# Router products carried in the attention's own matmuls, mask and maximum in one instruction, class rows returned through DRAM scratch

### What is the reference?

```python
# x: 128 images of 168 x 168; E = 16 experts, C = 256
h = token_tower(x, ...)                 # per image 16 window rows and one class row, 256 wide
h = concat([cls_tok, h], axis=1)        # 18 rows per image
# row attention, inside an image
n = layernorm(h)                        # (x - m) / sqrt(v + 1e-5)
scores = einsum('bid,bjd->bij', n, n)
attn = softmax(scores, axis=1)
h = h + einsum('bij,bjd->bid', attn, n)
# mixture of experts on layernorm(h): router, top 2 of 16, capacity 2 per image and expert
n2 = layernorm(h)
gate_probs = softmax(n2 @ w_router)     # softmax over the 16 experts
top_k, position, index, buf = dispatch(n2, gate_probs, cap=2)
o = (silu(buf @ w_gate) * (buf @ w_fc)) @ w_proj
h = h + collect(o, index, position, top_k)
```

### What was edited?

- Class rows of lot 0: one DMA writes the 112 rows to their places in `tower_rows`, and after its completion one DMA reads them back into all 16 tiles of `h_rows`. Before, 16 DMAs went straight from SBUF to SBUF. Lot 1 keeps its three small DMAs.
- Router: the 16 columns of the router matrix stand beside the transposed tile `nt_t`, so that the product of normalised rows n with themselves also gives n times router. ScalarE copies these 16 columns into `n_rows` beside n, so that the mix also gives attention times (n times router). ScalarE copies these 16 columns of the mix to `logit`. The tile's own part is n times router times its standard deviation, added on VectorE at the gate. The transposes of `h_rows`, their moves and the separate router products are gone.
- Mask and maximum: one `tensor_tensor_reduce` gives the negated masked products and the negated maximum; the exponential has scale -1.
- The scaling by the reciprocal sum moves from ScalarE to VectorE.
- The second normalisation's `bn_aggr` per tile is replaced for lot 0 by seven instructions over 16 tiles, and for lot 1 made at the end.
- The statistics of lot 1 are found after step 13 instead of before step 16, and the transposes and first products of lot 1 stand in the last steps of lot 0. VectorE does what stands beside a step after the step instead of before it.

```diff
         stack = ctx
         h_rows = sb("h_rows", [P, NT, CW])
-        n_rows = sb("n_rows", [P, NT, C])
-        nt_t = sb("nt_t", [P, 3, 2, R])
-        h_t = sb("h_t", [P, 3, 2, R])
+        n_rows = sb("n_rows", [P, NT, C + E])
+        nt_t = sb("nt_t", [P, 3, 2, R + E])
...
@@ -329,10 +329,17 @@
             def class_back(lot):
                 sp.wait_ge(h_in[lot], 16 * len(LOTS[lot]))
                 sp.wait_ge(pre_v, class_at(lot, 5))
-                for i, t in enumerate(LOTS[lot]):
-                    n = min(TI, class_images(lot)[1] - i * TI)
-                    sp.dma_start(h_rows[TOK - 1:n * TOK:TOK, t, :], cls_rows[lot][i * TI:i * TI + n, :])\
-                        .then_inc(h_in[lot], 16)
+                if lot == 0:
+                    rows0 = scratch_img[0:GI * EARLY, TOK - 1, :]
+                    sp.dma_start(rows0, cls_rows[0][0:GI * EARLY, :]).then_inc(cls_out, 16)
+                    sp.wait_ge(cls_out, 16)
+                    sp.dma_start(h_rows[TOK - 1:R:TOK, 0:LATE, :], rows0.rearrange("(t b) c -> b t c", b=TI))\
+                        .then_inc(h_in[0], 16)
+                else:
+                    for i, t in enumerate(LOTS[1]):
+                        n = min(TI, class_images(1)[1] - i * TI)
+                        sp.dma_start(h_rows[TOK - 1:n * TOK:TOK, t, :], cls_rows[1][i * TI:i * TI + n, :])\
+                            .then_inc(h_in[1], 16)
 
             def rows_back(t):
 
...
@@ -645,41 +652,40 @@
             def rows_move(t):
 
                 act.wait_ge(rows_turned, t + 1)
-                act.activation(nt_t[:, t % 3, :, :], ps[:, t % 2, 0:2 * R], ACT.Copy).then_inc(rows_moved, 1)
+                act.activation(nt_t[:, t % 3, :, 0:R], ps[:, t % 2, 0:2 * R].rearrange("p (m r) -> p m r", m=2), ACT.Copy).then_inc(rows_moved, 1)
 
             def normal(t):
 
-                act.activation(n_rows[0:R, t, :], h_rows[0:R, t, 0:C], ACT.Identity, bias=row_shift[0:R, t:t + 1],
+                act.activation(n_rows[0:R, t, 0:C], h_rows[0:R, t, 0:C], ACT.Identity, bias=row_shift[0:R, t:t + 1],
                                scale=row_rstd[0:R, t:t + 1]).then_inc(rows_normal[1], 1)
 
-            def h_turned_move(t):
-                act.wait_ge(h_turned, t + 1)
-                act.activation(h_t[:, t % 3, :, :], ps[:, 6, 0:2 * R], ACT.Copy).then_inc(h_turned_moved, 1)
+            def route_move(t):
+
+                act.wait_ge(added, t + 1)
+                act.activation(logit[0:R, t, :], ps[0:R, 4 + t % 2, C:C + E], ACT.Copy).then_inc(mix_routed, 1)
 
             def attention(lot, between, end):
                 lo, hi = LOTS[lot][0], LOTS[lot][-1] + 1
-                act.wait_ge(p2v, LOT_KNOWN[lot])
-                for t in range(lo + 1, min(lo + 4, hi), 2):
-                    normal(t)
-                for t in range(lo, lo + 3):
-                    rows_move(t)
+                if lot == 0:
+                    act.wait_ge(p2v, LOT_KNOWN[0])
+                    for t in (1, 3):
+                        normal(t)
+                    for t in range(3):
+                        rows_move(t)
                 for i in range(lo, end):
-                    between(i)
-                    if i % 2 == 0 and i + 5 < hi:
+                    if lot == 0 and i % 2 == 0 and i + 5 < hi:
                         normal(i + 5)
                     if i + 3 < hi:
                         rows_move(i + 3)
-                    if lo < i <= hi:
-                        t = i - 1
-                        act.wait_ge(inverted, t + 1)
-                        act.activation(s_slots[0:R, t % 4, :], s_slots[0:R, t % 4, :], ACT.Copy,
-                                       scale=soft2[0:R, t % 4, 2:3]).then_inc(weighted, 1)
-                    if lot == 0 and i >= ROUTE_FROM:
-                        h_turned_move(2 * (i - ROUTE_FROM) + 1)
+                    if lo + 4 <= i:
+                        route_move(i - 4)
                     if i < hi:
                         act.wait_ge(max_found, i + 1)
-                        act.activation(s_slots[0:R, i % 4, :], s_slots[0:R, i % 4, :], ACT.Exp,
+                        act.activation(n_rows[0:R, i, C:C + E], ps[0:R, 2 + i % 2, R:R + E], ACT.Copy)\
+                            .then_inc(nw_moved, 1)
+                        act.activation(s_slots[0:R, i % 4, :], s_slots[0:R, i % 4, :], ACT.Exp, scale=-1.0,
                                        bias=soft2[0:R, i % 4, 0:1], accum_out=soft2[0:R, i % 4, 1:2]).then_inc(exped, 1)
+                    between(i)
 
             def beside_early(i):
                 if i == 0:
@@ -693,25 +699,27 @@
                         class_ctx_move(1, m)
                 if i == 9:
                     class_agg(1)
-                if i >= ROUTE_FROM:
-                    h_turned_move(2 * (i - ROUTE_FROM))
-
-            def beside_late(i):
-                if i >= LATE + 5:
-                    h_turned_move(i - 5)
-
-            attention(0, beside_early, ROUTE_FROM + LATE // 2)
-            attention(1, beside_late, NT + 5)
+                if i == LATE:
+                    act.wait_ge(p2v, LOT_KNOWN[1])
+                    normal(LATE + 1)
+                    rows_move(LATE)
+                if i == LATE + 1:
+                    rows_move(LATE + 1)
+                if i == LATE + 2:
+                    rows_move(LATE + 2)
+
+            attention(0, beside_early, LATE + 4)
+            attention(1, lambda i: None, NT + 4)
             act.wait_ge(p2v, GATE_MAX)
             act.activation(gt1[0:R, :, :], gt1[0:R, :, :], ACT.Exp).then_inc(gate_exp, 1)
             def normal2(t):
 
                 if t < NT:
-                    act.activation(n_rows[0:R, t, :], h_rows[0:R, t, 0:C], ACT.Identity, bias=row_shift[0:R, t:t + 1],
+                    act.activation(n_rows[0:R, t, 0:C], h_rows[0:R, t, 0:C], ACT.Identity, bias=row_shift[0:R, t:t + 1],
                                    scale=row_rstd[0:R, t:t + 1]).then_inc(n_made, 1)
                 if 1 <= t <= NT:
                     act.wait_ge(n_made, t)
-                    act.activation(n_hi[0:R, t - 1, :], n_rows[0:R, t - 1, :], ACT.Copy).then_inc(hi_rounded, 1)
+                    act.activation(n_hi[0:R, t - 1, :], n_rows[0:R, t - 1, 0:C], ACT.Copy).then_inc(hi_rounded, 1)
 
             for t in range(EARLY_NORMALS):
                 normal2(t)
...
@@ -1081,10 +1089,13 @@
 
             def products(t):
                 pe.wait_ge(rows_moved, t + 1)
+                if t == 0:
+                    pe.wait_ge(router_set, 1)
                 if t >= 2:
-                    pe.wait_ge(sums_masked, t - 1)
+                    pe.wait_ge(max_found, t - 1)
+                    pe.wait_ge(nw_moved, t - 1)
                 for m in range(2):
-                    last = pe.matmul(ps[0:R, 2 + t % 2, 0:R], nt_t[:, t % 3, m, :], nt_t[:, t % 3, m, :],
+                    last = pe.matmul(ps[0:R, 2 + t % 2, 0:R + E], nt_t[:, t % 3, m, 0:R], nt_t[:, t % 3, m, :],
                                      start=(m == 0), stop=(m == 1))
                 last.then_inc(sums_done, 1)
 
@@ -1092,33 +1103,19 @@
                 pe.wait_ge(weighted, t + 1)
                 if t >= 2:
                     pe.wait_ge(added, t - 1)
-                pe.matmul(ps[0:R, 4 + t % 2, 0:C], s_slots[0:R, t % 4, :], n_rows[0:R, t, :],
+                    pe.wait_ge(mix_routed, t - 1)
+                pe.wait_ge(nw_moved, t + 1)
+                pe.matmul(ps[0:R, 4 + t % 2, 0:C + E], s_slots[0:R, t % 4, :], n_rows[0:R, t, :],
                           start=True, stop=True).then_inc(mixed, 1)
 
-            def turn_h(t):
-                pe.wait_ge(added, t + 1)
-                if t >= 1:
-                    pe.wait_ge(h_turned_moved, t)
-                for m in range(2):
-                    last = pe.transpose(ps[:, 6, R * m:R * m + R], h_rows[0:R, t, P * m:P * m + P], ident[0:R, 0:R])
-                last.then_inc(h_turned, 1)
-
-            def route(t):
-
-                pe.wait_ge(h_turned_moved, t + 1)
-                for m in range(2):
-                    last = pe.matmul(ps[0:R, 7, E * t:E * t + E], h_t[:, t % 3, m, :], router[:, m, :],
-                                     start=(m == 0), stop=(m == 1))
-                last.then_inc(logits_done, 1)
-
-            def attention(lot, begin, close, end):
+            def attention(lot, close, end):
                 lo, hi = LOTS[lot][0], LOTS[lot][-1] + 1
-                for t in range(lo, lo + 3):
-                    turn_rows(t)
-                for t in range(lo, lo + 2):
-                    products(t)
+                if lot == 0:
+                    for t in range(3):
+                        turn_rows(t)
+                    for t in range(2):
+                        products(t)
                 for i in range(lo, end):
-                    begin(i)
                     if i + 3 < hi:
                         turn_rows(i + 3)
                     if i + 2 < hi:
```

(155 more changed lines are left out.)

### Where does the old version spend its time?

How to read it: one execution, slowest core, us unless ns; L and a number is a source line. 1 busy time by engine, 2 the same in 40 slices (tenths; PEclk the granted TensorE clock), 3 DMA queues, 4 the chain that set the end, 5 groups by cost and what they waited for, 6 DMA issues and landing times.

```text
span 769.8 us, 15674 instructions
## 1 busy us (share of the span) xinstructions
PE 698.0 (91%) x5439; PEld 651.8 (85%) x5439; DVE 487.7 (63%) x1597; ACT 374.9 (49%) x785; POOL 225.2 (29%) x154
## 2 busy tenths in 40 slices
PE   3988999999999999999999999999984688379998
PEld 3887999999999999999999999999873566268877
DVE  4757576675767667576766757676772663862156
ACT  3234445455454555545555554544432553674443
POOL 2022424352442445334254433424002201350000
PEclk9999999999999999999999999999997895679999
DMA  9640315042131404314041331400120037000012
GB/s 293 188 143 1 110 48 151 12 138 86 62 104 44 149 20 128 101 47 114 34 149 36 113 102 47 133 18 8 31 87 12 25 108 222 0 1 1 0 42 83
DMA packets 45779, 61.43 MB, mean 80 GB/s; under 512 B 3040, under 2 KB 43184, under 8 KB 45744
## 3 DMA queue, kind: packets, MB, share of 16 engines
q1 hardware_dynamic: 44560, 59.70, 25.9%
q10 hardware_dynamic: 1184, 1.27, 0.5%
HBM read 56.09 MB, written 4.74 MB: 79 GB/s over the span
## 4 chain that ended last, share of the span: by engine, by line
PE 85%; DVE 8%; ACT 3%; SPq 1%; issue 1%; DMA 1%; POOL 0%; ACTq 0%; DVEq 0%
PE ps L760 33%; PE ps L917 9%; PE ps L947 8%; PE ps L909 4%; PE ps L1196 4%; PE ps L799 3%; PE ps L823 2%; PE ps L1239 2%; PE ps L786 2%; PE ps L812 2%; PE ps L1208 2%; PE ps L834 2%; PE ps L1110 1%; SPq L334 1%; PE ps L1087 1%
## 5 line engine op out<-in xcount | busy, mean ns | idle before, releaser
L439 POOL TENSOR_TENSOR x_lo<-x_raw,x_hi 128x1512 fp32r<-128x1512 f32 (+1 forms) x43 | 149.7, 3482 | 332.7 <-DVE patch L1449 146.0
L760 PE MATMUL ps<-x_hi,w_hi 128*128 128x378 f32 (+3 forms) x480 | 171.9, 358 | 15.1 <-DVE x_lo L1294 13.4
L760 PE MATMUL ps<-x_hi,w_lo 128*128 128x378 f32 (+3 forms) x480 | 167.0, 348 | 0.0
L760 PE MATMUL ps<-x_lo,w_hi 128*128 128x378 f32 (+3 forms) x480 | 166.2, 346 | 0.0
L760 PEld LDWEIGHTS ps<-x_hi,w_hi 128*128 128x128 f32 (+1 forms) x480 | 92.3, 192 | 16.2 <-issue 14.0
L1545 DVE BATCH_NORM_STATS2 stats<-tok 126x6 f32<-126x256 f32 x160 | 63.1, 419 | 50.6 <-ACT tok L568 50.6
L760 PEld LDWEIGHTS ps<-x_lo,w_hi 128*128 128x128 f32 (+1 forms) x480 | 92.4, 192 | 1.0
L760 PEld LDWEIGHTS ps<-x_hi,w_lo 128*128 128x128 f32 (+1 forms) x480 | 92.0, 192 | 0.7
L512 ACT ACTIVATE pe_t<-ps 128x378 f32<-128x378 f32 (+1 forms) x96 | 46.7, 487 | 85.5 <-PE ps L760 85.5
L917 PE MATMUL ps<-qk,pe_t 128*126 128x112 f32 x640 | 82.4, 271 | 0.0
L947 PE MATMUL ps<-spread,tok 126*128 126x112 f32 (+1 forms) x640 | 76.4, 273 | 2.2 <-DVE spread L1603 2.2
(11 more groups left out here) (277 smaller groups left out, 1197.9 us busy)
## 6 DMA issues: line engine op xcount, KB each, us to landing
x_raw<-in_x SPq DMA_DIRECT2D x32, 756.0 KB, 4.6
x_raw<-in_x SPq DMA_DIRECT2D x16, 792.0 KB, 4.9
x_raw<-in_x SPq DMA_DIRECT2D x32, 118.1 KB, 4.5
h_rows<-tower_rows SPq DMA_DIRECT2D x18, 127.0 KB
out_rows<-y_rows SPq DMA_DIRECT2D x18, 126.0 KB
tower_rows<-patch SPq DMA_DIRECT2D x16, 129.0 KB
w_proj<-in_w_proj SPq DMA_DIRECT2D x1, 2048.0 KB, 18.2
x_raw<-in_x SPq DMA_DIRECT2D x16, 123.8 KB, 4.9
```

What stands on the lines that cost most here:

```text
L439: pool.tensor_tensor(x_lo[:, 0:KFULL, c:c + n], x_raw[:, 0:KFULL, c:c + n], x_hi[:, 0:KFULL, c:c + n].bitcast(F32), ALU.subtract)
L760: mm = pe.matmul(ps[:, m, 0:w], wt[0:kk, k, P * m:P * m + P], xt[0:kk, k, c:c + w], start=(i == 0), stop=(i == NPR - 1))
```

### How fast was the old version?

| | |
|---|---|
| time, median of 3 runs | 772.6 us (769.4 to 775.03) |
| the profiled execution's own time | 771.51 us |
| its span | 769.8 us |
| mean granted TensorE clock | 0.962 |
| busy: PE, PEld, DVE, ACT, POOL | 698.0, 651.8, 487.7, 374.9, 225.2 us |
| the router's transposes and products (L1103, L1110) on PE | 9.3 and 13.5 us |
| DVE idle before the first `lot_stats` | 13.13 us |

### Faster or slower?

Change in run time: -1.4%.

| kernel | median us | runs | ratio to the kernel before (95% interval) |
|---|---|---|---|
| before | 773.12 | 769.4 to 775.03 | |
| after | 762.16 | 758.32 to 766.05 | 0.9857 (0.9816 to 0.9898) |

The kernel became 11 us faster, where 20 us were forecast; 762.16 lies just above the stated range of 745 to 761. The gain of 1.4% is clear of the noise, but under the 2% from which a change is called faster here; the forecast gave that outcome a chance of 0.03. The span of the profiled execution fell from 769.8 to 761.9 us.

A forecast was written before the change was run, and what follows sets the result against it. No engine is full from lot 0's class rows to the gate; one chain sets the end, so what leaves it comes off the time. 772.6 - 7.3 - 14.5 + 3 = 753.8 us, stated as 753, range 745 to 761.

The forecast's parts named there:

- The class rows: Before lot 0's first statistics: a scratch write and read back, 5.7 us, replace 16 DMAs issued in a row; minus 7.3 us.
- The router's drain: From step 11 to lot 1: without the router's transposes, moves and products, 29.5 us become about 15; minus 14.5 us.
- the addition: New instructions and logits inside lot 1, about 2 us, and aggregations and a logit addition at its end, about 1 us.
- The step that failed: Attention steps: VectorE loses one reduction and gains one scaling, about even, so no term in the sum.
- the strongest way to the other side: Attention: half clock and new ScalarE waits make 19 steps 3 us instead of 1.7; 25 us, near 778; slower given 0.02.

### Why was the prediction wrong in size?

**Main cause.** The change makes the products of tile i+2 wait for a small ScalarE copy of tile i's router columns, and that copy stands behind the move of the next transposed tile in ScalarE's queue. Transpose, move, copy, products, mix and the next transpose thereby form one serial loop between two engines. It cost 13.5 us in the first half of the attention: the stage from the attention's first statistics to its step 11 took 48.8 us, against 35.3 us in the kernel before. With that one copy moved ahead of the move and nothing else changed the kernel took 750.9 us instead of 762.16, and the stage 34.8 us.

**The clock's share.** In the loop TensorE paused 0.71 us ahead of each products, its granted clock was 0.50 (1.2 GHz) in all of 600 to 624 us, and a step with nothing else in it took 3.3 us; once the clock was 1.00 (2.4 GHz), from 628 us, such a step took 2.1 us (630.78 to 632.89, 1.6 us with the copy moved), still more than the 1.5 us of a step of the kernel before. With the pause filled by two unused matmuls a step the clock was full from 592 to 624 us, the stage took 37.4 us and the kernel 755.1 us. So in these traces 11.4 of the 13.5 us came by way of the clock and 2.1 us by the loop's waits at full clock; by the medians the filling brought 7 us, and moving the copy as well another 6 us. The clock's share is thus the larger one or about half, and open to that extent. That the clock is no chance of one execution is shown by its mean over the whole of each of four executions: 0.949 to 0.959 in the kernel after, 0.966 to 0.973 with the copy moved or the pause filled. The copy moved and the pause filled together gave 749.14 us, no gain over the moved copy alone that the intervals would show, as the moved copy also brought the clock back (1.00 from 608 us). What sets the low clock off is not the busy time of a stretch alone: the kernel before was granted 1.00 while TensorE was busy 2.41 of 4 us, the kernel after 0.50 while it was busy 3.29 of 4 us. The Trainium skill, "TensorE: Matmul & The Clock Gate", section "What's actually happening", says that the clock is gated at one of two rates according to how busy the engine has lately been; the two levels, 0.50 and 1.00, and the rise when the pauses are filled agree with that.

**The class rows: right.** The forecast was that a write to scratch and a read back, two DMA legs of 2.85 us, take the place of 16 DMAs issued in a row, for 7.3 us less. VectorE's wait for the class rows fell from 13.13 to 5.22 us, by 7.9 us; with this part alone the kernel took 767.33 us beside 774.49. The two legs were not alike: the write started at 574.78 and let the read start at 576.68, 1.9 us, while the read took 3.2 us to release VectorE at 579.92. The Trainium skill, "DMA: Bandwidth & Descriptors", section "Anatomy of one DMA — SWDGE (gpsimd) path", gives some 2.0 us of fixed time for one DMA issued from GpSimd. These came from SyncE; the write's 1.9 us is close to it, the read's 3.2 us is more.

**The router's drain: right in sum.** The forecast was 14.5 us less between step 11 and the last three tiles (lot 1), as the router's own transposes and products are gone, with 3 us added later, in all 11.5 us. From step 11 to lot 1's first step the time fell from 29.5 to 16.4 us, 13.1 us less. From step 11 to the second normalisation it fell from 35.9 to 23.4 us, and the gate, from there to its last `hot` instruction, grew from 12.5 to 13.1 us: 12.0 us net. So the gain was 1.4 us smaller and the addition, 1.1 us, was 1.9 us smaller than forecast; that the two misses nearly cancel is luck. The router's work, lot 1's earlier statistics and products, the joined mask and maximum and the moved scaling were not run apart, so this sum is shown for them together only.

**The step that failed.** The sum had no term for steps 0 to 10. It took them as unchanged because VectorE's work per step was about even (one reduction less, one scaling more), and left out who waits for whom. In the place of nothing the traces showed 13.5 us. The loop was named as the strongest way to the other side, with the clock at half and 3 us a step instead of 1.7 in all nineteen steps, for 25 us; it was given the tail of the range instead of a term in the sum. It came in a milder form: the clock was at half from 600 to 624 us, in steps 3 to 10, and from step 0 to step 11 a step took 3.8 us on average, against 2.6 us in the kernel before, where other work beside the steps had made them longer than 1.7 us too. Without the loop, the forecast of 753 us would have been 2 us from the 750.9 us of the kernel with the copy moved.

**Check of the sum.** In the two profiled executions -7.9 (class rows), +13.5 (steps 0 to 10), -12.5 (to the second normalisation) and +0.5 (gate) make -6.4 us; the tower happened to reach the class rows 1.6 us earlier, which gives -8.0 beside -7.9 us of span. The medians differ by 11 us, as the profiled execution of the kernel after (763.6 us) is above its median of 762.16 and that of before (771.51 us) below its median of 773.12.

### What carries over to other kernels?

When a change makes a producer wait for one more consumer of a buffer, look where that consumer stands in its engine's queue: if an instruction that waits for the producer's previous output is ahead of it, the two engines run in turns. Put the copy that frees the buffer first. And draw the cycle of waits of a software pipeline once around, with both clock levels of TensorE, before taking the step as the busiest engine's time. Here the serial loop cost twice, as its pauses also went with a low clock (7 us by the medians when they were filled); filling the pause shows how much of the loss the clock is, moving the wait removes it.

### What did the runs show of the hardware?

- Pauses of 0.71 us in steps of 3.3 us, with TensorE busy 3.29 of 4 us, went with a granted clock of 0.50 that stayed for over 20 us; it was unexpected that so busy an engine would be held there. Two matmuls more a step and the clock was 1.00 in the same stretch.
- The joined mask and maximum took 0.27 to 0.29 us and 0.08 us for reading the accumulator, where the addition and the reduction had taken 0.27 and 0.28 us one after the other.
- Sixteen DMAs of 7 KB from one queue took 11.89 us to issue, 0.74 us each; one write and one read of all 112 rows took 5.1 us together.
